# Row maxima over 1024 keys in one reduction instead of two over 512 and a join

### What does this kernel compute?

```python
a = _layer_norm(audio_kv, ln_gamma, ln_beta)
Q = (hidden_states @ Wq.T).reshape(B, Tt, HEADS, HEAD_DIM).transpose(0, 2, 1, 3)   # 16 heads of 32
K = (a @ Wk.T).reshape(B, Ta, HEADS, HEAD_DIM).transpose(0, 2, 1, 3)               # 1024 keys
V = (a @ Wv.T).reshape(B, Ta, HEADS, HEAD_DIM).transpose(0, 2, 1, 3)
scores = jnp.einsum('bhtd,bhsd->bhts', Q, K) * scale
attn = jax.nn.softmax(jnp.where(mask, scores, -jnp.inf), axis=-1)
out = jnp.einsum('bhts,bhsd->bhtd', attn, V)
return hidden_states + jnp.tanh(gate) * (out @ Wo.T)
```

### Which lines change?

The two key halves of one head and query half are filled into two neighbouring banks, and one reduction over both gives the final maximum: 32 reductions of 1024 columns instead of 64 of 512, and no join. In the 24 tiles ahead of the loop, pairs alternate between banks 0, 1 and banks 2, 3; in the loop, all pairs go to banks 0, 1. TensorE now waits before the first half of a pair, for the reduction of the pair whose banks it takes, and the first step's second scores wait for all reductions of the 24 tiles.

```diff
@@ -213,7 +213,6 @@
     small = places["small"]
     decay_all = at("decay_all", small, [P, ET])
     tg = at("tg", small + 8, [P, 1])
-    mx = at("mx", small + 16, [P, 2, HALF, GH * QT])
     mxx = at("mxx", small + 48, [P, 2, GH * QT])
     w_maa1 = at("w_maa1", places["maa1"], [P, ET, 5 * MIX])
 
@@ -336,7 +335,7 @@
     query_copied, query_placed = sem("query_copied"), sem("query_placed")
     query_filled, query_high, query_low = sem("query_filled"), sem("query_high"), sem("query_low")
     mask_made, rows_set, q_ones_set = sem("mask_made"), sem("rows_set"), sem("q_ones_set")
-    scores_filled, scores_read, max_ready, max_turned = (sem(n) for n in ("scores_filled", "scores_read", "max_ready", "max_turned"))
+    scores_filled, scores_read, max_turned = (sem(n) for n in ("scores_filled", "scores_read", "max_turned"))
     max_taken, max_placed, scored, exp_done = (sem(n) for n in ("max_taken", "max_placed", "scored", "exp_done"))
     pv_done, added, summed, sum_inverted = sem("pv_done"), sem("added"), sem("summed"), sem("sum_inverted")
     o_read, o_normed, tg_ready, out_filled = sem("o_read"), sem("o_normed"), sem("tg_ready"), sem("out_filled")
@@ -363,6 +362,10 @@
 
 
         return EXP + 2 + h if g == G - 1 else MEAN2 if (g, h) == (2, 0) else KQ - 1 if (g, h) == (2, 1) else KQ - 1 + h
+
+    def score_bank(tile):
+
+        return tile % HALF + (EXP if tile < N_FIRST and tile // HALF % 2 else 0)
 
     def lows(g):
 
@@ -961,16 +964,13 @@
                                   ALU.subtract).then_inc(query_low, 1)
 
         def maximum(tile):
-            dve.wait_ge(scores_filled, tile + 1)
-            g, i = tile // NS, tile % NS
-            n = i // HALF
-            dve.reduce_max(mx[:, g % 2, i % HALF, n:n + 1], bank[:, tile % 2, :], AX.X).then_inc(scores_read, 1)
-
-        def join_maxima(g):
-            dve.wait_ge(scores_read, (g + 1) * NS)
-            if g >= 2:
-                dve.wait_ge(max_turned, g - 1)
-            dve.tensor_tensor(mxx[:, g % 2], mx[:, g % 2, 0, :], mx[:, g % 2, 1, :], ALU.max).then_inc(max_ready, 1)
+            if tile % HALF == HALF - 1:
+                dve.wait_ge(scores_filled, tile + 1)
+                g, n = tile // NS, tile % NS // HALF
+                if g >= 2 and n == 0:
+                    dve.wait_ge(max_turned, g - 1)
+                b = score_bank(tile) - 1
+                dve.reduce_max(mxx[:, g % 2, n:n + 1], bank[:, b:b + HALF, :], AX.XY).then_inc(scores_read, 1)
 
         def take_maxima(g):
 
@@ -998,16 +998,12 @@
                 query_low_part(1)
             if made in QUERY_AT and QUERY_AT[made][1] == ET - 1:
                 query_low_part(QUERY_AT[made][0])
-            if tile == NS - 1:
-                join_maxima(0)
             if tile == NS + AHEAD - 1:
                 take_maxima(0)
             if made in LAST_KEYS and LAST_KEYS[made] % ET == ET - 1:
                 key_parts(G - 1, LAST_KEYS[made] // ET - (G - 1) * HALF)
         for step in range(N_STEP):
             g, kt = step // KT, step % KT
-            if step in TURNS:
-                join_maxima(TURNS[step])
             for tile in score_slots(step):
                 maximum(tile)
             if step in TURNS:
@@ -1354,13 +1350,13 @@
             if g < N_LAID:
                 pe.wait_ge(query_copied, 2 * (g * GH + j + 1))
                 pe.wait_ge(query_low, g * GH + j + 1)
-            if tile >= 2:
-                pe.wait_ge(scores_read, tile - 1)
-            pe.matmul(bank[:, tile % 2, :], q_rows[0:MASK_ROW + 1, g, j, qt * P:(qt + 1) * P],
+            if h == 0 and tile >= HALF * 2:
+                pe.wait_ge(scores_read, tile // HALF - (1 if tile < N_FIRST else 0))
+            pe.matmul(bank[:, score_bank(tile), :], q_rows[0:MASK_ROW + 1, g, j, qt * P:(qt + 1) * P],
                       k_rows[g][0:MASK_ROW + 1, j, h * L:(h + 1) * L], start=True, stop=True).then_inc(scores_filled, 1)
 
         def turn_maxima(g):
-            pe.wait_ge(max_ready, g + 1)
+            pe.wait_ge(scores_read, (g + 1) * NS // HALF)
             if g == 0:
 
                 pe.wait_ge(query_low, lows(G))
@@ -1373,6 +1369,9 @@
             g, kt = step // KT, step % KT
             if step >= 2:
                 pe.wait_ge(exp_done, step - 1)
+            elif step == 0:
+
+                pe.wait_ge(scores_read, N_FIRST // HALF)
             elif step == 1:
 
                 pe.wait_ge(key_low, N_KEYS)
@@ -1407,7 +1406,7 @@
 
             if t == 0:
                 pe.wait_ge(*weight_loaded("Wo2"))
-                pe.wait_ge(scores_read, N_SCORE)
+                pe.wait_ge(scores_read, N_SCORE // HALF)
             pe.wait_ge(o_normed, t + 1)
             for m in range(ET):
                 ins = pe.matmul(out_bank(m), tile_of(W["Wo2"], t, m), o[:, t, 0:Q], start=(t == 0 and m % 2 == 0),
```

### What did one profiled run look like?

One profiled execution on the slowest core, in us unless ns is written; L12 is line 12 of the kernel. 1 busy time (PEld: TensorE's weight loads), 2 busy tenths in 40 slices (PEclk: granted clock), 3 DMA queues, 4 the chain that ended last, 5 costly groups with the idle time before them and its releaser, 6 DMA issues.

```text
span 354.3 us, 3987 instructions; the slowest of 8 cores (348.1 to 354.3 us)
## 1 busy us (share of the span) xinstructions
PE 303.5 (86%) x1490; PEld 180.9 (51%) x1490; DVE 219.8 (62%) x345; ACT 115.9 (33%) x185; POOL 134.8 (38%) x84
## 2 busy tenths in 40 slices
PE   3399599979999969777856999999979899999983
PEld 1144235533887634443444458578844455456552
DVE  0228985960103999999979742471498985953312
ACT  1079878101341210000010240532171355554630
POOL 1000962660000454555544562001200496949550
PEclk9879979989999999999968999999999999999997
DMA  7999700012102000300150000928501360000001
GB/s 149 217 338 318 256 1 0 3 41 98 41 0 88 31 2 0 118 3 1 24 215 0 0 0 9 278 60 193 121 0 50 83 139 2 1 2 0 2 2 60
DMA packets 13764, 26.09 MB, mean 74 GB/s; under 512 B 2206, under 2 KB 4031, under 8 KB 13744
## 3 DMA queue, kind: packets, MB, share of 16 engines
q1 hardware_dynamic: 13680, 25.81, 25.9%
q10 hardware_dynamic: 64, 0.02, 0.0%
HBM read 18.14 MB, written 0.52 MB: 53 GB/s over the span
## 4 chain that ended last, share of the span: by engine, by line
PE 55%; DVE 31%; issue 5%; DMA 4%; ACT 3%; SPq 0%; DVEq 0%
PE bank L1036 16%; DVE st L827 12%; PE bank L1047 10%; PE bank L1265 8%; PE bank L1380 4%; PE bank L1397 4%; DMA c<-in_ctxT 4%; DVE mx L967 3%; PE bank L1359 3%; DVE kv L818 3%; PE bank L1413 3%; DVE sq L757 2%; PE bank L1387 2%; ACT q_rows L707 2%; DVE mix_recept L783 1%
## 5 line engine op out<-in xcount | busy, mean ns | idle before, releaser
L491 POOL TENSOR_TENSOR rs<-st,r_sb 128x516 f32<-128x516 f32 x32 | 39.5, 1235 | 78.8 <-DVE st L827 78.8
L827 DVE TENSOR_TENSOR_SCAN st<-w_sb,kv 128x258 f32<-128x258 f32 x64 | 52.7, 864 | 0.0
L967 DVE TENSOR_REDUCE mx<-bank 128x1 f32<-128x512 f32 x64 | 41.6, 684 | 11.8 <-PE bank L1359 11.4
L727 ACT ACTIVATE pt<-bank 128x1024 f32<-128x1024 f32 x32 | 32.7, 1024 | 26.3 <-PE bank L1380 24.4
L524 POOL TENSOR_TENSOR acc<-acc,pt 128x1024 f32<-128x1024 f32 x15 | 35.8, 2390 | 2.6 <-ACT pt L727 1.7
L1359 PE MATMUL bank<-k_rows,q_rows 97*128 97x512 f32 x64 | 27.7, 476 | 5.1 <-ACT q_rows L707 2.5
L1265 PE MATMUL bank<-c,w_Wk 128*128 128x512 f32 x64 | 31.1, 612 | 0.0
L1036 PE MATMUL bank<-w_Wv,c 128*128 128x512 f32 x64 | 30.3, 624 | 0.0
L1036 PE MATMUL bank<-v_hi,pick 128*128 128x258 f32 x64 | 21.6, 358 | 8.0 <-DVE kv L818 7.4
L469 POOL TENSOR_TENSOR c<-c,rstd_c 128x512 f32<-128x512 f32 x8 | 15.1, 1923 | 33.4 <-ACT rstd_c L532 33.4
L818 DVE TENSOR_TENSOR kv<-bank,k_sb 128x516 f32<-128x516 f32 x32 | 21.9, 688 | 5.1 <-PE bank L1036 3.7
(11 more groups left out here) (194 smaller groups left out, 532.7 us busy)
## 6 DMA issues: line engine op xcount, KB each, us to landing
k_rows<-k_part SPq DMA_DIRECT2D x48, 128.0 KB
c<-in_ctxT SPq DMA_DIRECT2D x2, 1024.0 KB, 15.7
w_Wv<-in_Wv SPq DMA_DIRECT2D x2, 1024.0 KB, 15.9
w_Wk<-in_Wk SPq DMA_DIRECT2D x2, 1024.0 KB, 8.6
w_Wo<-in_Wo SPq DMA_DIRECT2D x2, 1024.0 KB, 11.9
xin<-in_xT SPq DMA_DIRECT2D x2, 512.0 KB, 5.7
w_Wr<-in_Wr SPq DMA_DIRECT2D x1, 1024.0 KB, 15.1
w_Wg<-in_Wg SPq DMA_DIRECT2D x1, 1024.0 KB, 16.3
```

The costliest lines, as they stand in the source:

```text
L491: pool.tensor_tensor(rs[:, u % NRS], st[:, u % 2, :, 0:OWN], r_sb[:, u // NPAIR, :].unsqueeze(1).to_broadcast([P, PAIR, OWN]), ALU.mult).t ...
L727: act.activation(pt[step % NPT][:].rearrange("p (e j) q -> p e (j q)", e=2), bank[:, e:e + 2, :], ACT.Exp, scale=SCALE).then_inc(exp_done, 1)
L827: ins = dve.tensor_tensor_scan(st[:, u % 2, i, 1:OWN + 1], w_sb[:, u // NPAIR, :], kv[:, u % 2, i, :], 0.0, ALU.mult, ALU.add)
L967: dve.reduce_max(mx[:, g % 2, i % HALF, n:n + 1], bank[:, tile % 2, :], AX.X).then_inc(scores_read, 1)
```

### What were the times without the change?

| | |
|---|---|
| median of 3 runs | 357.87 us |
| profiled execution, slowest core (core 3), span | 354.3 us |
| spans of the 8 cores | 348.1 to 354.3 us |
| TensorE matmuls busy | 303.5 us (86%) |
| VectorE busy | 219.8 us (62%) |
| ScalarE, GpSimd busy | 115.9 us, 134.8 us |
| chain that ended last | PE 55%, DVE 31%, issue 5% |
| first-pass maxima (L967), 64 | 41.6 us busy, 684 ns each |
| first-pass scores (L1359), 64 | 27.7 us busy, 476 ns each |

### What did the forecast say?

The prediction took TensorE as full in a steady loop step, with room on VectorE. Its terms, 2.7 + 1 + 1.2 + 1 - 0.5 - 1 = 4.4 us, less overlap about 4, gave 361.8 us, range 358.6 to 364.6.

### Faster or slower?

The kernel now needs 3.3% more time.

The changed kernel takes 370.98 us (median of 5 runs, 367.56 to 371.32) against 357.87 us before (355.45 to 391.64): a ratio of 1.033 over the runs that can be compared, with a 95% interval of 1.024 to 1.042. It is slower. The profiled execution took 367.56 us, its slowest core (core 3 again) a span of 365.8 us against 354.3 us.

The account below looks back on a forecast made before the run.

Parts of the forecast that it names:

- A wide reduction takes 1.22 us and saves little.: On VectorE: one reduction over both banks takes 1.22 us, against two of 0.61 us each when back to back.
- Pair, reduction, next pair takes 2.03 us in place of 1.70: Attention loop's first 20 steps: 0.66 + 1.22 + 0.15 = 2.03 us against 1.70; seven to nine steps lose 0.33 us each.
- all terms of this kind: Loop waits: 2.7 us in steady steps, 1.2 us behind the loop's head, 1 us at VectorE's reciprocal and normalisation.
- Step 0 starts about 1 us later: Head of the loop: second scores wait for banks holding the last first-pass tiles, starting at about 280 instead of 278.97.
- Four banks and the joins give 1.5 us back.: Gains: four banks let the first pass run ahead, about 0.5 us; the joins go, some 1 us.
- The sum, 4 us.: Whole kernel: losses less gains come to 4.4 us, less what overlaps about 4 us slower.
- The way to the other side, 356.5 us,: Loop rival: wide reduction and release under 0.9 us fit the 1.70 us period, only gains remain; no separate chance given.

### Why was the prediction wrong: the arithmetic of the waits held, the clock wasn't in it?

The forecast was 361.8 us, 358.6 to 364.6, from 357.87; measured were 370.98 us. The main cause of the outcome is a fall of TensorE's granted clock from 2.4 to 1.2 GHz in the attention loop, brought on by waits that the change puts into TensorE's stream at the head of the loop (2.35 and then 0.94 us). On the slowest core steps 0 to 8 took 23.4 us at a granted clock of 0.50, where the kernel before took 14.4 us at 1.00. With wide reductions at full clock they take 16.3 us, as seen on three cores with the first wait filled by unused matmuls. So of these 9.0 us the waits themselves are 1.9 and the clock is 7.1.

Point by point:

- *A wide reduction takes 1.22 us and saves little.* Right: 1221 ns each, 38.9 us for all against 41.6.
- *Pair, reduction, next pair takes 2.03 us in place of 1.70, since both banks come back together and late.* Right: at full clock the period is 2.04 us. Steps 0 to 8 lose 1.9 us by it at full clock, steps 8 to 20 another 1.0; I had put some 4.9 us on all terms of this kind. The join that stood in steps 0 to 8 is already taken off in the 1.9.
- *Step 0 starts about 1 us later, since its banks are now taken.* Right as a net figure on three cores: measured from the first tile, it starts 1.1 us later on the cores whose clock held until then, and 2.5 us later on the other five, which had 3.4 us of half clock ahead of the loop. It is made of two parts that I had wrong: from the start of the last tile to step 0 it is 2.7 us in place of 0.3, so 2.4 us later, and the last tile itself comes 1.3 us earlier. I had VectorE two pairs behind at that point; in the kernel before it was one, and it became two because TensorE ran ahead. What I read past was the other side of that: TensorE, no longer held between the last tiles, sits idle for 2.35 us in one piece, where before its longest wait there was 0.63 us.
- *Four banks and the joins give 1.5 us back.* From step 20 on it is 0.3 us. Ahead of the loop it is those 1.3 us on three cores, where I had put 0.5, and the later step 0 takes them back. On the other five nothing of it is left: TensorE runs ahead to a point where it waits for ScalarE's query copies in one piece of 2.3 us, and behind that the clock is at half for 3.4 us.
- *The sum, 4 us.* At full clock the terms give 1.1 + 1.9 + 1.0 - 0.3 = 3.7 us, close to it, and in part by luck: the waits in the loop are 2.9 us in place of 4.9, while the head of the loop costs a net 1.1 where I had 0.5, and the joins give 0.3 where I had 1. **The step that failed is that all durations were taken from rows at full clock and kept so.** The forecast turned each wait into its own length and never asked what TensorE does after it. On the slowest core the missing term is 1.4 us ahead of the loop and 7.1 us in steps 0 to 8: 8.5 us, over twice the rest; with the 3.7 that makes 12.2 us, of which 11.5 are left in the span.
- *The way to the other side, 356.5 us,* needed a reduction and release under 0.9 us. The reduction alone measured 1.22 us, as the forecast itself had it, so this rival was ruled out from the start.

That idle time is the cause, and not the waits' place or the wide reductions as such, rests on four runs, the last above all. With the new wait alone added to the old kernel, 1.33 us of idleness in front of step 0, the clock fell on all 8 cores, for 6.8 to 27.3 us, where in the kernel before two lost it. With the wide reductions in the loop alone and no wait at step 0, it was at half for 13.7 to 34.1 us on cores 4 to 7; on five of the 8 cores it fell with a single wait of 0.85 us. From the first score tile to the last step that kernel took 96.9 us, against 93.8 for the whole change and 83.1 before (medians over the cores): that half of the change costs no less than all of it. With the banks exchanged, so that the wait at step 0 shrank from 2.35 us to 0.62 us, waits of 1.02 and 0.94 us were left behind it; the clock fell on all 8 cores too, and the kernel took 1.016 times as long as before (1.004 to 1.028), which isn't clear of the changed kernel's 1.033 (1.024 to 1.042). And with every such wait filled with unused matmuls, while the waits stayed, it fell on none of the 8 cores in the loop, and steps 0 to 8 took 16.9 us. That doesn't bring the time back: this kernel is 7.7 us over the one before up to the last step, for the waits stay, the unused matmuls take time, and the half clock ahead of the loop is still there.

Idle time is thus what the fall needs, but its length alone doesn't settle it. With only the first wait filled, two waits of 0.94 us were left on every core; five cores lost their clock there and three kept it. Ahead of the loop the kernel before has a wait of some 1.7 us, and its clock held on all 8 cores.

The Trainium skill knows such kernels. Its page "TensorE: Matmul & The Clock Gate", section "HAM oscillation — how this bites in real kernels", tells of a kernel whose waits for DMA throttle the array again each time; section "A second HAM failure mode: psum-queue depth-cycling" of a kernel that cycles through PSUM banks and in which the small idle moments between groups of matmuls come often enough for the clock to oscillate. The traces here agree with the second in that waits of 0.85 to 1.02 us, for PSUM banks to come free, were enough, and a clock of 0.50 stood behind them; but it didn't swing: in the changed kernel it fell at the head of the loop and stayed down for 17 to 24 us.

What stays open is why the clock, once down, stays there for 17 to 24 us although TensorE is then busy for 22.3 of 23.4 us; why two cores of the kernel before also lost it (10.2 and 6.8 us); and why the same waits cost some cores their clock and others not.

### What carries over to other kernels?

Where TensorE runs without slack, a change on another engine is to be judged by the idle stretches that it opens on TensorE and by the clock behind them, and not by the sum of its waits alone: the sum forecast here was 4 us, and 13.1 us were measured. Merging two short operations into one that frees both buffers at its end turns two releases into a single late one; in the loop there were only two banks, and nothing covered it. Whether a third and fourth bank in the loop would have covered it was not tried. When a wait can't be avoided, look first at the granted clock behind it; keeping TensorE at work in it can hold the clock, but each unused matmul in a full step is paid for.

### What did the runs show of the hardware that was not expected?

- The granted clock can fall with a wait of TensorE of under 1 us (0.85 us on five cores with wide reductions in the loop alone, 0.94 us on others), and held through waits of 0.95 us on six cores and some 1.7 us on eight. Once down, a core stayed at 1.2 GHz for up to 27.3 us at a time with TensorE busy nearly throughout. At that clock a step of the changed kernel took 3.02 us, and from step 3 on the waits for the wide reduction disappeared under it: from the wait list alone the loop looked healthy.
- Cores running the same program at the same time differed: with step 0's wait filled, three cores held the clock up to step 8, and five lost it (6.8 to 20.5 us). In one execution each, 2 cores of the kernel before, 5 of this one and all 8 of the changed kernel lost it at the head of the loop, and the slowest core sets the time.
- A reduction over two PSUM banks (128x1024) took 1221 ns, where one over a bank took 684: 147 ns were saved by merging two, but back to back two narrow ones had taken 1.29 us together, so only 0.07 us was left.
